# Narrower second matmuls in the scores and in values times probabilities of cross attention

## The edit

In both products the second matmul of each pair, which has the low part of the stationary operand, streams the 128 columns of the high part alone instead of all 256, and adds its result onto the first half of the accumulator. The product of the two low parts is no longer computed; the second half holds the product of high and low alone. Everything else stays.

```diff
                 for b in range(HB):
                     n = HB * t + b
                     pe.matmul(sc[:, b, :], v_hi[:, n, v], pp[:, b, :], start=True, stop=False)
-                    last = pe.matmul(sc[:, b, :], v_lo[:, n, v], pp[:, b, :], start=False, stop=True)
+                    last = pe.matmul(sc[:, b, 0:P], v_lo[:, n, v], pT_hi[:, b, :], start=False, stop=True)
                 last.then_inc(pv_done, 1)
...
                         pe.matmul(sc[:, b, :], q_hi[:, t], kk[:, b, :], start=True, stop=False)
-                        last = pe.matmul(sc[:, b, :], q_lo[:, t], kk[:, b, :], start=False, stop=True)
+                        last = pe.matmul(sc[:, b, 0:P], q_lo[:, t], k_hi[:, b, :], start=False, stop=True)
                     last.then_inc(sc_done, 1)
```

## What the kernel has to compute

```python
h_q = (x @ w_q.T).reshape(b, lq, H, DH)
h_k = (key_value_states @ w_k.T).reshape(b, lk, H, DH)
h_v = (key_value_states @ w_v.T).reshape(b, lk, H, DH)
score = jnp.einsum('bqhd,bkhd->bhqk', h_q, h_k)
score = score + position_bias[None]
...
score = jax.nn.softmax(score, axis=-1)
...
attn = jnp.einsum('bhqk,bkhd->bqhd', score, h_v).reshape(b, lq, H * DH)
out = attn @ w_out.T
```

## Where the time went without the edit

| | value |
|---|---|
| median time | 1194.13 us |
| span of the profiled execution | 1189.9 us |
| TensorE matmuls busy | 1153.3 us (97%), 6534 instructions |
| weight loads busy | 1003.4 us (84%), 6534 instructions |
| VectorE busy | 796.8 us (67%) |
| ScalarE busy | 461.0 us (39%) |
| GpSimd busy | 301.3 us (25%) |
| granted TensorE clock | 9 tenths or more in each of the 40 slices |

### Profiler output for the unedited kernel

The page is one execution under the profiler, slowest core; times in us unless marked ns, Lnnn a source line. Parts: engine busy times, 40 slices in busy tenths (PEclk is TensorE's granted clock), DMA queues, the critical chain, the costliest instruction groups (busy, mean ns, idle before and its releaser), DMA issues.

```text
span 1189.9 us, 18716 instructions
## 1 busy us (share of the span) xinstructions
PE 1153.3 (97%) x6534; PEld 1003.4 (84%) x6534; DVE 796.8 (67%) x1878; ACT 461.0 (39%) x1091; POOL 301.3 (25%) x173
## 2 busy tenths in 40 slices
PE   7799899999999999999999999999999997999998
PEld 6678688888888888888888888888888885888886
DVE  7878766666666666666666666666666677777775
ACT  6513443434333443444433443434343334222221
POOL 2302232313222323313132323313132221221221
PEclk9999999999999999999999999999999999999999
DMA  7301011201010101201010101111010001322211
GB/s 281 91 2 36 18 34 52 66 22 53 22 53 22 53 22 53 71 26 53 22 53 22 53 22 53 55 42 53 22 53 22 27 27 53 107 106 106 90 69 71
DMA packets 20036, 64.19 MB, mean 54 GB/s; under 512 B 3104, under 2 KB 5152, under 8 KB 19888
## 3 DMA queue, kind: packets, MB, share of 16 engines
q1 hardware_dynamic: 20016, 63.94, 16.4%
HBM read 61.83 MB, written 2.10 MB: 54 GB/s over the span
## 4 chain that ended last, share of the span: by engine, by line
PE 89%; DVE 8%; issue 1%; ACT 1%; DMA 1%; POOL 0%; SPq 0%; DVEq 0%; POOLq 0%
PE psum L998 25%; PE psum L999 25%; PE psum L1000 25%; PE psum L1164 3%; PE psum L1165 2%; PE psum L1119 2%; PE psum L1120 2%; PE psum L1108 2%; DVE xT_lo L588 1%; DVE R L588 1%; DVE stat L599 1%; DMA X<-in_x 1%; DVE X L767 1%; PE psum L1012 0%; DVE X L669 0%
## 5 line engine op out<-in xcount | busy, mean ns | idle before, releaser
L588 DVE TENSOR_TENSOR R<-psum,R 128x512 fp32r<-128x512 f32 (+1 forms) x265 | 176.0, 686 | 173.6 <-ACT R L411 173.6
L411 ACT ACTIVATE R<-psum 128x512 fp32r<-128x512 f32 (+1 forms) x265 | 150.6, 597 | 276.3 <-PE psum L1000 261.8
L357 POOL TENSOR_TENSOR R<-RAW,R 128x1024 fp32r<-128x1024 f32 x64 | 154.5, 2414 | 396.6 <-ACT R L411 396.6
L411 ACT ACTIVATE R<-RAW 128x1024 fp32r<-128x1024 f32 (+2 forms) x189 | 147.1, 793 | 226.2 <-DVE RAW L833 127.1
L998 PE MATMUL psum<-xT_hi,R 128*128 128x512 f32 x432 | 169.7, 393 | 5.0 <-DVE xT_lo L588 5.0
L999 PE MATMUL psum<-xT_lo,R 128*128 128x512 f32 x432 | 169.1, 392 | 0.0
L1000 PE MATMUL psum<-xT_hi,R 128*128 128x512 f32 x432 | 168.7, 391 | 0.0
L998 PE MATMUL psum<-R 128*128 128x512 f32 x384 | 152.0, 396 | 4.9 <-DVE R L588 3.0
L999 PE MATMUL psum<-R 128*128 128x512 f32 x384 | 150.9, 393 | 0.0
L1000 PE MATMUL psum<-R 128*128 128x512 f32 x384 | 150.0, 391 | 0.0
L532 ACT ACTIVATE RAW<-RAW,u_nmx 128x128 f32<-128x128 f32 x256 | 99.9, 391 | 127.8 <-DVE u_nmx L867 127.8
(11 more groups left out here) (120 smaller groups left out, 2109.5 us busy)
## 6 DMA issues: line engine op xcount, KB each, us to landing
RAW<-in_weights SPq DMA_DIRECT2D x64, 512.0 KB, 4.1
RAW<-in_words SPq DMA_DIRECT2D x11, 773.0 KB, 4.4
RAW<-in_scales SPq DMA_DIRECT2D x11, 768.0 KB, 5.7
RAW<-in_ctxT SPq DMA_DIRECT2D x1, 2048.0 KB, 12.0
RAW<-in_ctx SPq DMA_DIRECT2D x1, 2048.0 KB, 17.7
RAW<-in_ab SPq DMA_DIRECT2D x1, 2048.0 KB, 7.7
RAW<-in_bias SPq DMA_DIRECT2D x16, 128.0 KB, 3.8
out_x<-X SPq DMA_DIRECT2D x8, 256.0 KB, 2.1
```

The source lines that it names most:

```text
L357: pool.tensor_tensor(w_lo[k], RAW1[:, k * BLK:(k + 1) * BLK], w_hi[k].bitcast(F32), ALU.subtract).then_inc(w_ready[k], 1)
L411: return act.activation(o, i, ACT.Copy, **k)
L588: return dve.tensor_tensor(o, a, b.bitcast(F32), ALU.subtract)
```

## Forecast, written ahead of the run

TensorE was taken to set the pace in cross attention. Narrow matmuls at a weight-load floor of about 110 ns instead of 119 save 4.6 us over 512, taken as 4 us: 1190 us, range 1184 to 1252 us.

## Measured

The edit hardly moved the run time (-0.27%).

The changed kernel takes 1190.2 us (median of 11 runs, 1188.41 to 1191.86) against 1193.19 us before (11 runs): ratio 0.9973, 95% interval 0.9964 to 0.9983, that is 2.0 to 4.3 us less. The profiled execution has a span of 1187.4 us.

What follows compares the result with a forecast made beforehand.

Steps and rivals of the forecast that it cites:

- TensorE time there goes straight to the end: Cross attention, 64 rounds: TensorE is 89% of the chain of waits, so its time removed or added there moves the end.
- The full gain of 28 us: 512 narrowed matmuls: priced by columns, 128 columns take 64 ns, saving 55 ns each, to 1166 us; not expected in full.
- The transposes as its witness: Loop's only 128-column matmuls, with weights of their own, start 109 ns apart; taken as a possible floor set by weight load.
- 9 ns for each narrow matmul, 4.6 us: 512 narrowed matmuls: at the weight-load floor each takes about 110 ns instead of 119, saving 4.6 us.
- a part that is lost: Narrow matmuls leave less time to load the next weights, so the 4.6 us gain was taken as 4 us.
- What the wide slot is made of: 256-column matmuls in cross attention: 119 ns each, split into 111 ns for columns and some 8 ns beside them.
- The slower side, 1251 us: Narrow fp32r matmuls at four times the wide column price take 230 ns, adding 57 us; chance of over 0.2% slower 0.40.

## Review

### Why the prediction was right, and where its steps were off

The change narrowed the second matmul of each pair; the wide one kept its 256 columns. The main cause of the small gain: the narrow matmul streams in no more than about 60 ns, but the next matmul can't begin until its own 128 columns of weights are loaded, and that takes about 109 ns. So the narrow matmul's slot (the time from the start of one load to the start of the next) fell from 120 ns to 109 and not to 60. The number that shows it: with the weights of the next matmul cut to 64 columns the kernel took 1170.12 us, against 1190.2 us for the changed kernel, while the same cut in the narrow matmul's own weights gave 1188.05 us.

The forecast was 1190 us, 4 us less than before, for the reason that the runs showed. That it meets the 1190.2 us so closely is luck in part: it started from 1194.13 us, the median of three runs, and eleven runs gave 1193.19 us, so the gain was 3.0 us (2.0 to 4.3).

- **TensorE time there goes straight to the end.** The prediction said that what TensorE loses or gains in these lines comes out at the end, since nothing else was waited for. Right: the bursts of four pairs became 32 ns x 128 = 4.1 us shorter and the time 3.0 us (2.0 to 4.3); when short weights in all four matmuls of the two products took another 56 ns from each of 384 pairs, 21.5 us, the time fell by 21.1 us.
- **The full gain of 28 us doesn't come.** It had priced a 128-column matmul at 64 ns by its columns, and then held against it the transposes, 128 columns wide and 109 ns apart, as a floor set by the weight load. Right: the record of the stream fell by 60 ns, from 283 to 223, but pairs went from 240 to 231 ns only. Streaming 64 columns instead of 128 left them at 229 ns. The transposes as its witness were a guess that came out: that their own pace comes from their loads isn't shown, and the records of these loads are shorter, 141 ns against some 190 ns for the loads of the changed products.
- **9 ns for each narrow matmul, 4.6 us, less a part that is lost.** The size came out near, and the floor of 110 ns too: from load start to load start a narrow slot fell from 120 to 109 ns, and it stayed at 109 with only 64 columns streamed. The part to be lost was mis-stated: less time to load the next weights is the floor itself and no second cost. What was lost lies in the wide slots, which grew from 120 to 122 ns; why isn't shown. So a pair gained 9 ns.
- **What the wide slot is made of.** The prediction took 119 ns as 111 for the columns and 8 beside them. That the 8 ns come with every matmul did not hold: with 64 columns of weights and all four streams 256 wide, slots were 114 ns instead of 120, and the kernel took 1188.62 us. About 6 ns of the wide slot go with the weights. By which way isn't shown: with 64 columns of weights in the narrow matmuls alone, whose load runs under the wide stream, the wide slot stayed at 121 ns.
- **The slower side, 1251 us.** It had feared four times the price per column for a narrow fp32r matmul. No run shows any surcharge: with short weights behind it a narrow slot is 59 ns, half of a wide one. The highest price that the prediction had read was the transposes' one, twice the wide price per column, and at that a narrow slot would have been no longer than a wide one. The factor of four rested on no row, so the 0.40 given to it was too much, and the range reached 60 us too high.

The Trainium skill's page "TensorE: Matmul & The Clock Gate", section "LDWEIGHTS (loading the stationary operand)", says that a load's time goes with the columns of weights, at 1.2 per ns; by this the estimate is 107 ns for 128. The traces agree: behind a narrow matmul, 64 columns less took the record of the wide matmul's load from 188 to 135 ns, 53 ns or 0.83 ns a column, and with 128 columns the next load follows after 109 ns. The Trainium skill's same page, section "Back-to-back issue gap", gives about 81 ns a matmul for a stream of loads and matmuls with 128 columns. By that figure the estimate would have been (120 - 81) x 512 = 20 us of gain; these fp32r matmuls don't reach it, as a narrow slot with 128 columns of weights loading behind it took 109 ns.

### What to carry to other kernels

Before columns are taken off a matmul, compare its stream with the load of the weights that come next: a stream shorter than that load, here 109 ns for 128 columns of fp32r weights and so about as long as 256 streamed columns, gains almost nothing by fewer columns. What helps there is a shorter load behind the narrow matmul. In the records such a floor hides: the narrow record gets shorter, the one behind it longer by nearly the same, and only the distance from pair to pair, or between the starts of the loads, tells.

### What was not expected of the hardware

The slot of a wide matmul of 256 columns was itself not quite free of its weights: with 64 columns of them it fell from 120 to 114 ns, which made the kernel before 5.8 us faster by the medians. Records tell little of such slots: between the changed kernel and the one with half the weights in all four matmuls the narrow record stayed at about 222 ns, though its slot went from 109 to 59 ns. And TensorE's busy time over the whole span rose from 1153.3 to 1154.8 us under the change while the span fell by 2.5 us. Most of the rise lies ahead of the changed lines, where busy time went from 107.2 us (the first 122.8 us of the span) to 111.5 us (the first 123.6 us); from the first of the changed products to the last it fell from 857.1 to 853.5 us.
